# The experts' first layer split in two: 128 slots as moving columns, the last 22 slots stationary in a branch of their own

## The chip, the cores and the metric

The kernel runs on 1 core of one Trainium2 chip. The metric is the device time of one execution in microseconds (us), median of several runs.

## What is computed

960 tokens (64 clips of 15 patches) go through a patch embedding, a linear attention and a mixture of experts, in float32. The part that the change touches is the last:

```python
C = capacity(960, 8)            # 150 slots in each of the 8 experts
top1 = argmax(tokens @ gate)    # one expert for each token
dispatch = einsum('tec,th->ech', sec_mask, tokens)   # [8, 150, 512]
hmid = einsum('ech,ehi->eci', dispatch, wi)          # wi [8, 512, 2048]
hmid = gelu(hmid)
eout = einsum('eci,eih->ech', hmid, wo)              # wo [8, 2048, 512]
out  = einsum('tec,ech->th', combine_weights, eout)
```

## The kernel before

Up to about 222 us the program embeds, attends and routes the tokens; `PLAN` sets the order there, and the change leaves it alone. From there the 8 experts follow one another. Each engine has its own instruction list, written by hand, and the lists meet at semaphores.

For one expert e, TensorE (`expert`, L1115) does this:

- **First layer.** For each of WP = 4 pieces j of `wi` (a ring slot of 128 x 4 x 512 floats) it computes 4 blocks of 128 hidden units by 4 steps over the 512 inputs: 16 float32 matmuls, with 128 x 128 of the weights stationary and `xTe` (the tokens of the expert, transposed, 150 columns for the 150 slots) moving. The profile records each float32 matmul twice, so a piece is 32 records and an expert 128. After piece 1, `slots_turned` (L1103) transposes the next expert's tokens (8 records).
- ScalarE applies the gelu to each piece (`hmT`, 150 columns for each block, L676), and then splits the first 128 columns into a leading part `hm_hi` (`hm_leading`, L670); VectorE makes the remainder `hm_lo` (`hm_trailing`, L715). Both do the same to the second weight `wo`, block by block, through a ring of WB = 4 blocks (`leading`, L666, waits for `wo_used` of four blocks earlier; `trailing`, L715).
- **Second layer.** For each of 16 blocks n three matmuls of 512 columns in the fp32r format (hi x hi, hi x lo, lo x hi, `mm3`) accumulate the 128 first slots in `ps_y`.
- **The last 22 slots' second layer.** TensorE reads the expert's token count into a register (`value_load`, L1146) and, where it is over 128, runs 64 float32 matmuls with the 22 columns of `hmT` stationary and 128 columns of `wo` moving, four at a time in four column groups of 32 (`ps_o`, L1148 to L1152).
- SyncE loads the pieces of expert e + 2 into the ring of 16 slots: each piece of `wi` after `hm_ps` (its own use in the first layer), the pieces of `wo` after `rest_done` (the next expert's first matmul). VectorE combines with the residual (`combined`, L904) and GpSimd scatters the rows.

```python
for c in range(4):
    for k in range(KC):
        ins = mm(ps_h[j % 2][:, c // 2, (c % 2) * CAP:(c % 2 + 1) * CAP],
                 ring[s][:, k, c * P:(c + 1) * P], xTe[:, q, k], k == 0, k == KC - 1)
```

## Time and profile before

| | us |
|---|---|
| median of 3 runs | 474.33 (474.14 to 476.56) |
| the profiled execution: its own time | 471.71 |
| its span | 469.9 |
| first matmul of expert 0 | at 222.00 of the span |
| TensorE busy | 436.3 (93% of the span) |
| mean granted clock of TensorE | 0.979 |

All times of rows are microseconds from the start of the span. The profiled execution lies 2.6 us below the median, and 1.8 us above its own span.

### The profile page before, as it was taken

What the parts mean: (1) busy time and instruction counts of PE and PEld (TensorE: products, weight loads), DVE (VectorE), ACT (ScalarE), POOL (GpSimd) and SP (SyncE); (2) the same over time, 40 slices, a digit from 0 to 9 for tenths busy, and PEclk for the clock granted to TensorE, in tenths of its full rate; (3) what the DMA queues carried; (4) which work ended last, traced back from release to release, by engine and by line L of the source; (5) the groups of instructions that cost most, each with busy time, mean ns of one, the idle gap of its engine ahead of it and who ended that gap; (6) DMA issues with size and microseconds to landing.
All of it is one profiled execution on the core that took longest, in us unless ns stands there. A gap on an engine that the chain in (4) does not pass through costs nothing.

```text
span 469.9 us, 8074 instructions
## 1 busy us (share of the span) xinstructions
PE 436.3 (93%) x3269; PEld 372.0 (79%) x3269; DVE 259.2 (55%) x555; ACT 216.7 (46%) x364; POOL 95.2 (20%) x91
## 2 busy tenths in 40 slices
PE   1888997999999999989999999999999999999991
PEld 0466785886778777779988979899898998988981
DVE  3768963438737588873264374734637236355370
ACT  3856653544344431441373463725547146354460
POOL 1089722112201200015200047030120300301001
PEclk9999997999999999988999999999999999999997
DMA  7946171000000089815999999989899498740000
GB/s 248 272 132 174 43 216 37 1 0 1 2 1 0 2 314 399 299 53 159 315 396 404 396 404 348 394 293 349 315 348 374 144 349 304 251 161 21 1 0 28
DMA packets 46271, 93.40 MB, mean 199 GB/s; under 512 B 3410, under 2 KB 3556, under 8 KB 46229
## 3 DMA queue, kind: packets, MB, share of 16 engines
q1 hardware_dynamic: 42647, 84.49, 51.1%
q0 software_dynamic: 2592, 6.47, 4.4%
q10 hardware_dynamic: 990, 1.84, 1.2%
q8 instruction: 31, 0.51, 0.4%
q14 instruction: 11, 0.09, 0.0%
HBM read 82.57 MB, written 10.99 MB: 199 GB/s over the span
## 4 chain that ended last, share of the span: by engine, by line
PE 84%; DVE 6%; DMA 4%; SPq 2%; issue 1%; ACT 1%; POOL 0%; DVEq 0%; POOLq 0%; ACTq 0%
PE ps_s L931 33%; PE ps_p L931 26%; PE ps_t L931 22%; DMA raw<-in_w_tok 2%; SPq L427 2%; DVE stats L701 1%; PE ps_t L979 1%; DMA xs_rows<-h 1%; DMA xt<-in_x 1%; PE ps_p L1110 1%; PE ps_t L995 1%; DVE nbias L710 1%; DVE wout_lo L715 1%; DVE xT_lo L715 1%; DVE h L745 0%
## 5 line engine op out<-in xcount | busy, mean ns | idle before, releaser
L931 PE MATMUL ps_s<-xTe,ring 128*128 128x150 f32 x1024 | 134.4, 291 | 1.9 <-DVE xTe L872 1.0
L931 PEld LDWEIGHTS ps_s<-xTe,ring 128*128 128x128 f32 x1024 | 131.7, 189 | 4.2 <-issue 4.2
L715 DVE TENSOR_TENSOR wout_lo<-ring,wout_hi 128x512 fp32r<-128x512 f32 x128 | 84.2, 688 | 23.3 <-ACT wout_hi L666 22.8
L666 ACT ACTIVATE wout_hi<-ring 128x512 fp32r<-128x512 f32 x128 | 78.6, 626 | 6.2 <-PE ps_t L931 2.7
L676 ACT ACTIVATE hmT<-ps_s 128x600 f32<-128x600 f32 x32 | 21.5, 672 | 117.6 <-PE ps_s L931 117.6
L715 DVE TENSOR_TENSOR hm_lo<-hmT,hm_hi 128x512 fp32r<-128x512 f32 x32 | 22.1, 690 | 71.4 <-ACT hm_hi L670 71.4
L931 PE MATMUL ps_t<-wout_hi,hm_hi 128*128 128x512 f32 x128 | 51.6, 403 | 0.5 <-DVE wout_lo L715 0.5
L931 PE MATMUL ps_t<-wout_lo,hm_hi 128*128 128x512 f32 x128 | 50.0, 391 | 0.0
L931 PE MATMUL ps_t<-wout_hi,hm_lo 128*128 128x512 f32 x128 | 49.9, 390 | 0.0
L536 POOL DMA_INDIRECT out<-eorow,to_idx x8 | 8.1, 1016 | 151.3 <-DVE eorow L910 151.0
L931 PEld LDWEIGHTS ps_t<-wout_hi,hm_hi 128*128 128x128 f32 x128 | 24.0, 188 | 8.7 <-DVE wout_lo L715 3.4
L931 PEld LDWEIGHTS ps_t<-wout_hi,hm_lo 128*128 128x128 f32 x128 | 24.1, 188 | 5.2
L931 PEld LDWEIGHTS ps_t<-wout_lo,hm_hi 128*128 128x128 f32 x128 | 24.0, 188 | 4.2
L931 PE MATMUL ps_p<-wtok_hi,xT_hi 128*120 128x512 f32 x64 | 26.0, 407 | 0.7 <-DVE xT_lo L715 0.7
L931 PE MATMUL ps_p<-wtok_hi,xT_lo 128*120 128x512 f32 x64 | 25.3, 395 | 0.0
L931 PE MATMUL ps_p<-wtok_lo,xT_hi 128*120 128x512 f32 x64 | 25.2, 394 | 0.0
L701 DVE BATCH_NORM_STATS2 stats<-h 120x6 f32<-120x512 f32 x24 | 16.6, 693 | 7.5 <-POOL h L479 6.9
L670 ACT ACTIVATE hm_hi<-hmT 128x512 fp32r<-128x512 f32 x32 | 20.1, 627 | 0.8
L785 DVE TENSOR_TENSOR ssb<-ps_s,cst 120x480 f32<-120x480 f32 x32 | 19.2, 648 | 0.4 <-PE ps_s L931 0.3
L505 POOL DMA_INDIRECT xs_rows<-rows,dst_idx x8 | 8.1, 1010 | 51.7 <-issue 50.2
L494 POOL TENSOR_TENSOR kq<-qT,ksum 128x480 f32<-128x480 f32 x8 | 8.1, 1008 | 50.2 <-DVE qT L761 29.0
L518 POOL DMA_INDIRECT res<-h_rows,from_idx x8 | 8.3, 1043 | 48.2 <-DVE from_idx L868 46.1
(155 smaller groups left out, 713.0 us busy)
## 6 DMA issues: line engine op xcount, KB each, us to landing
ring<-in_wi SPq DMA_DIRECT2D x32, 1024.0 KB, 14.0
ring<-in_wout SPq DMA_DIRECT2D x32, 1024.0 KB, 14.3
xt<-in_x SPq DMA_DIRECT2D x8, 480.0 KB, 4.3
xs_rows<-h SPq DMA_DIRECT2D x8, 301.2 KB, 5.3
raw<-in_w_tok SPq DMA_DIRECT2D x2, 1024.0 KB, 9.0
out<-h SPq DMA_DIRECT2D x8, 240.0 KB, 8.5
h_rows<-h SPq DMA_DIRECT2D x8, 240.0 KB, 8.4
xrow<-xs_rows ACTq DMA_DIRECT2D x6, 300.0 KB, 7.6
```

The lines of the kernel that those rows point to most:

```text
L427: sp.dma_start(xs_v[e // 2, e % 2], z.rearrange("p (c d) -> p c d", c=2)).then_inc(z_out, 16)
L494: nc.gpsimd.tensor_tensor(per(kqs[g][:, m]), per(qTs[g][:, m]), ksum[:, i].unsqueeze(2).to_broadcast([P, HT // NPATCH, NPATCH]), ALU.mult) ...
L505: pool.indirect_dma_start(out=xs_dram, out_offset=bass.IndirectOffsetOnAxis(ap=dst_idx[:, i:i + 1], axis=0), in_=rows[:, i], in_offset=Non ...
L518: pool.indirect_dma_start(out=res[:, q], out_offset=None, in_=h2_dram, in_offset=bass.IndirectOffsetOnAxis(ap=from_idx[:, e:e + 1], axis=0 ...
L536: pool.indirect_dma_start(out=out, out_offset=bass.IndirectOffsetOnAxis(ap=to_idx[:, e:e + 1], axis=0), in_=eorow[:, q], in_offset=None, b ...
L666: nc.scalar.activation(wouts[0][:, n % WB], ring[s][:, n % 4], ACT.Copy).then_inc(wo_hi, 1)
L670: nc.scalar.activation(hms[0][:, 4 * j:4 * j + 4], hmT[:, 4 * j:4 * j + 4, 0:P], ACT.Copy).then_inc(hm_hi, 1)
L676: nc.scalar.activation(hmT[:, 4 * j:4 * j + 4].rearrange("p (b k) t -> p b (k t)", b=2), ps_h[j % 2][:, :, 0:2 * CAP], ACT.Gelu).then_inc( ...
L701: ins = nc.vector.bn_stats(stats[:, r, b], src[:, b * C:(b + 1) * C])
L715: return nc.vector.tensor_tensor(lo, src, hi.bitcast(F32), ALU.subtract)
L785: nc.vector.tensor_tensor(ssb[:, h].rearrange("p (m t) -> p m t", m=KC), ps_s[0:TT, h, 0:HT].rearrange("p (m t) -> p m t", m=KC), mask, AL ...
L931: return nc.tensor.matmul(o, a, b, start=first, stop=last, **kw)
```

## The change

- The first layer moves 128 columns, not 150: `ps_h` is one PSUM bank for a piece, `hmT` holds two pieces in turn (128 columns for each block), and the gelu of a piece, now 128 x 512, waits for `hm_lo` of two pieces earlier.
- The last 22 slots' first layer goes into a branch of its own, taken where the token count is over 128, between the first and the second layer. Their tokens (32 columns of `xTe`, the last 10 of them zeros) are stationary and the weights move, 512 columns at a time, for the 4 pieces in four column groups: 16 float32 matmuls into `ps_r`, 32 partitions for each piece. The register is loaded there, ahead of this branch, and serves both branches.
- In every expert, taken or not, ScalarE applies the gelu to `ps_r` (`hmR`, 128 x 512) after `leading(7)`, TensorE turns it by 4 transposes of 128 x 128 (`ps_rT`) ahead of block 6 of the second layer, and VectorE copies the result (`hmRT`, 128 x 512) after `trailing(11)`. The second branch takes `hmRT` stationary in place of `hmT`, and waits for `rest_sb`.
- `hm_leading(3)` and `hm_trailing(3)` move up by one block (after block 5, not 6).
- SyncE loads all four `wi` pieces of expert e + 2 after `rest_hm` (the first matmul of the second layer).
- VectorE clears, once, the padding of `xTe` and 32 columns of `ps_r`, after its first copy.

```diff
--- before.py
+++ after.py
@@ -290,7 +290,7 @@
         at[0] = shared
         ring = [place(f"ring{s}", [P, KC, C]) for s in range(SLOTS)]
         xrow = place("xrow", [CH, 2, 2, C])
-        xTe = place("xTe", [P, 2, KC, CAP])
+        xTe = place("xTe", [P, 2, KC, P + DH])
         end, at[0] = at[0], h2_at
         eorow = place("eorow", [P, 2, C])
         eorest = place("eorest", [P, 2, P])
@@ -300,7 +300,10 @@
         at[0] = end
         hms = halves("hm", [P, KI, P])
         wouts = halves("wout", [P, WB, C])
-        hmT = place("hmT", [P, KI, CAP])
+        hmT = place("hmT", [P, 2, 4, P])
+
+        hmR = place("hmR", [P, 4 * P])
+        hmRT = place("hmRT", [P, 4, WP, DH])
 
         ident = fst[:, 0:P]
 
@@ -308,7 +311,7 @@
         ps_p = psum("ps_p", [P, 2, 512])
         ps_t = psum("ps_t", [P, 2, 512])
         ps_s = psum("ps_s", [P, 4, 512])
-        ps_h = [ps_s[:, 0:2], ps_s[:, 2:4]]
+        ps_h, ps_r, ps_rT = [ps_s[:, 0], ps_s[:, 1]], ps_s[:, 2], ps_s[:, 3]
         ps_y, ps_o = ps_t[:, 0], ps_t[:, 1]
 
 
@@ -344,6 +347,8 @@
         counts_rdy, rank_read = sem("counts_rdy"), sem("rank_read")
         rowT_ps, rowT_sb, hm_ps, g_sb, hm_hi, hm_lo, y_sb = (sem(n) for n in (
             "rowT_ps", "rowT_sb", "hm_ps", "g_sb", "hm_hi", "hm_lo", "y_sb"))
+        pad_clear, rest_hm, rest_g, rest_T, rest_sb = (sem(n) for n in (
+            "pad_clear", "rest_hm", "rest_g", "rest_T", "rest_sb"))
         wo_hi, wo_lo, wo_used, rest_done = sem("wo_hi"), sem("wo_lo"), sem("wo_used"), sem("rest_done")
 
         block = ctx.enter_context(nc.Block())
@@ -455,7 +460,7 @@
                     e, j = 2 * (i - 1) + s // PIECES, s % PIECES
 
                     if j < WP:
-                        sp.wait_ge(hm_ps, WP * e + j + 1)
+                        sp.wait_ge(rest_hm, e + 1)
                     else:
                         sp.wait_ge(rest_done, e + 1)
                     piece(i, s)
@@ -667,15 +672,14 @@
 
                     def hm_leading(j):
                         act.wait_ge(g_sb, WP * e + j + 1)
-                        nc.scalar.activation(hms[0][:, 4 * j:4 * j + 4], hmT[:, 4 * j:4 * j + 4, 0:P],
-                                             ACT.Copy).then_inc(hm_hi, 1)
+                        nc.scalar.activation(hms[0][:, 4 * j:4 * j + 4], hmT[:, j % 2], ACT.Copy).then_inc(hm_hi, 1)
 
                     for j in range(WP):
                         leading(j)
                         act.wait_ge(hm_ps, WP * e + j + 1)
-                        nc.scalar.activation(
-                            hmT[:, 4 * j:4 * j + 4].rearrange("p (b k) t -> p b (k t)", b=2),
-                            ps_h[j % 2][:, :, 0:2 * CAP], ACT.Gelu).then_inc(g_sb, 1)
+                        if WP * e + j >= 2:
+                            act.wait_ge(hm_lo, WP * e + j - 1)
+                        nc.scalar.activation(hmT[:, j % 2].rearrange("p c t -> p (c t)"), ps_h[j % 2], ACT.Gelu).then_inc(g_sb, 1)
                         if j == 1 and i + 1 < E // 2:
 
                             if e == 0:
@@ -687,8 +691,13 @@
                             hm_leading(j)
                     for n in range(WB, BLOCKS):
                         leading(n)
-                        if n == WB + 2:
+                        if n == WB + 1:
                             hm_leading(WP - 1)
+                        if n == WB + 3:
+                            act.wait_ge(rest_hm, e + 1)
+                            if e >= 1:
+                                act.wait_ge(rest_T, e)
+                            nc.scalar.activation(hmR[:], ps_r, ACT.Gelu).then_inc(rest_g, 1)
 
 
         @block.vector
@@ -869,7 +878,9 @@
                                         ALU.min).then_inc(token_idx, 1)
 
             dve.wait_ge(row0_ps, 1)
-            nc.vector.tensor_copy(xTe[:, 0], ps_s[:, :, 0:CAP]).then_inc(rowT_sb, 1)
+            nc.vector.tensor_copy(xTe[:, 0, :, 0:CAP], ps_s[:, :, 0:CAP]).then_inc(rowT_sb, 1)
+            nc.vector.memset(xTe[:, :, :, CAP:P + DH], 0.0)
+            nc.vector.memset(ps_r[:, HT:4 * P], 0.0).then_inc(pad_clear, 1)
             for i in range(E // 2):
                 for q in range(2):
                     e = 2 * i + q
@@ -883,7 +894,7 @@
                     def hm_trailing(j):
                         dve.wait_ge(hm_hi, WP * e + j + 1)
                         part = [w[:, 4 * j:4 * j + 4] for w in hms]
-                        rest(part[1], hmT[:, 4 * j:4 * j + 4, 0:P], part[0]).then_inc(hm_lo, 1)
+                        rest(part[1], hmT[:, j % 2], part[0]).then_inc(hm_lo, 1)
 
                     for j in range(WP):
                         trailing(j)
@@ -892,12 +903,16 @@
                         if j == 1 and e + 1 < E:
 
                             dve.wait_ge(rowT_ps, e + 1)
-                            nc.vector.tensor_copy(xTe[:, 1 - q].rearrange("p (b k) t -> p b (k t)", b=2),
-                                                  ps_p[:, :, 0:2 * CAP]).then_inc(rowT_sb, 1)
+                            nc.vector.tensor_copy(xTe[:, 1 - q, :, 0:CAP].rearrange("p (b k) t -> p b k t", b=2),
+                                                  ps_p[:, :, 0:2 * CAP].rearrange("p b (k t) -> p b k t", k=2)).then_inc(rowT_sb, 1)
                     for n in range(WB, BLOCKS):
                         trailing(n)
+                        if n == WB + 1:
+                            hm_trailing(WP - 1)
+                        if n == 2 * WB + 3:
+                            dve.wait_ge(rest_T, e + 1)
+                            nc.vector.tensor_copy(hmRT[:].rearrange("p b j t -> p (b j t)"), ps_rT).then_inc(rest_sb, 1)
                         if n == WB + 2:
-                            hm_trailing(WP - 1)
                             if e == 1:
                                 tokens_of_slots()
 
@@ -1124,13 +1139,24 @@
                         pe.wait_ge(g_sb, WP * e + j - 1)
                     for c in range(4):
                         for k in range(KC):
-                            ins = mm(ps_h[j % 2][:, c // 2, (c % 2) * CAP:(c % 2 + 1) * CAP],
-                                     ring[s][:, k, c * P:(c + 1) * P], xTe[:, q, k], k == 0, k == KC - 1)
+                            ins = mm(ps_h[j % 2][:, c * P:(c + 1) * P],
+                                     ring[s][:, k, c * P:(c + 1) * P], xTe[:, q, k, 0:P], k == 0, k == KC - 1)
                             if e >= 1 and j == c == k == 0:
                                 ins.then_inc(rest_done, 1)
                     ins.then_inc(hm_ps, 1)
                     if j == 1 and e + 1 < E:
                         slots_turned(e + 1, 1 - q)
+                if e == 0:
+                    pe.wait_ge(counts_rdy, 1)
+                    pe.wait_ge(pad_clear, 1)
+                else:
+                    pe.wait_ge(rest_g, e)
+                tokens = pe.value_load(counts[0:1, e:e + 1], min_val=0, max_val=TOKENS)
+                with pe.If(tokens > P):
+                    for k in range(KC):
+                        for j in range(WP):
+                            mm(ps_r[DH * j:DH * (j + 1)], xTe[:, q, k, P:P + DH], ring[q * PIECES + j][:, k],
+                               k == 0, k == KC - 1)
                 for j in range(WP):
                     if j == 0 and e >= 1:
                         pe.wait_ge(y_sb, e)
@@ -1138,16 +1164,26 @@
                     for b in range(4):
                         n = 4 * j + b
                         pe.wait_ge(wo_lo, BLOCKS * e + n + 1)
-                        ins = mm3(ps_y, of(hms, every, n), of(wouts, every, n % WB), n == 0, n == BLOCKS - 1)
+                        if n == WB + 2:
+
+                            pe.wait_ge(rest_g, e + 1)
+                            if e >= 1:
+                                pe.wait_ge(rest_sb, e)
+                            for c in range(4):
+                                ins = nc.tensor.transpose(ps_rT[:, c * P:(c + 1) * P], hmR[:, c * P:(c + 1) * P], ident)
+                            ins.then_inc(rest_T, 1)
+                        first = mm(ps_y, hms[0][:, n], wouts[0][:, n % WB], n == 0, False)
+                        if n == 0:
+                            first.then_inc(rest_hm, 1)
+                        mm(ps_y, hms[0][:, n], wouts[1][:, n % WB], False, False)
+                        ins = mm(ps_y, hms[1][:, n], wouts[0][:, n % WB], False, n == BLOCKS - 1)
                         ins.then_inc(wo_used, 1)
 
-                if e == 0:
-                    pe.wait_ge(counts_rdy, 1)
-                tokens = pe.value_load(counts[0:1, e:e + 1], min_val=0, max_val=TOKENS)
+                pe.wait_ge(rest_sb, e + 1)
                 with pe.If(tokens > P):
                     for n in range(BLOCKS):
                         for c in range(KC):
-                            mm(ps_o[DH * c:DH * c + REST, 0:P], hmT[:, n, P:CAP],
+                            mm(ps_o[DH * c:DH * c + REST, 0:P], hmRT[:, n % 4, n // 4, 0:REST],
                                ring[q * PIECES + WP + n // 4][:, n % 4, c * P:(c + 1) * P],
                                n == 0, n == BLOCKS - 1)
 
```

Where TensorE stands between the two layers (expert 0; `ring_112` to `ring_115` are the pieces of `wi`). Before:

```order
L931 MATMUL ps_s<-xTe,ring_115 128x150 [waits g_sb,slot_in3]
L931 MATMUL ps_s<-xTe,ring_115 128x150 x15
L931 MATMUL ps_t<-wout_hi,hm_hi 128x512 [waits wo_lo,hm_lo]
L931 MATMUL ps_t<-wout_lo,hm_hi 128x512
```

And now (four of the sixteen `32x512` rows):

```order
L946 MATMUL ps_s<-xTe,ring_115 128x128 [waits g_sb,slot_in3]
L946 MATMUL ps_s<-xTe,ring_115 128x128 x15
L1154 TENSOR_LOAD counts [waits pad_clear,counts_rdy]
L1154 ISA x2
L1155 COMPARE_AND_BRANCH
L946 MATMUL ps_s<-ring_112,xTe 32x512
L946 MATMUL ps_s<-ring_113,xTe 32x512
L946 MATMUL ps_s<-ring_114,xTe 32x512
L946 MATMUL ps_s<-ring_115,xTe 32x512
```

The load of the register, two instructions on it, a branch and 16 matmuls have moved in between the layers; the end of an expert keeps only its branch.

Where ScalarE stands in the second layer (the middle experts alike; `ring_117` and `ring_118` are pieces of `wo`). Before:

```order
L676 ACTIVATE hmT<-ps_s 128x600 [waits hm_ps]
L666 ACTIVATE wout_hi<-ring_117 128x512 [waits wo_used,slot_in5]
L666 ACTIVATE wout_hi<-ring_117 128x512 [waits wo_used] x2
L670 ACTIVATE hm_hi<-hmT 128x512 [waits g_sb]
L666 ACTIVATE wout_hi<-ring_117 128x512 [waits wo_used]
L666 ACTIVATE wout_hi<-ring_118 128x512 [waits wo_used,slot_in6]
```

And now:

```order
L682 ACTIVATE hmT<-ps_s 128x512 [waits hm_lo,hm_ps]
L671 ACTIVATE wout_hi<-ring_117 128x512 [waits wo_used,slot_in5]
L671 ACTIVATE wout_hi<-ring_117 128x512 [waits wo_used]
L675 ACTIVATE hm_hi<-hmT 128x512 [waits g_sb]
L671 ACTIVATE wout_hi<-ring_117 128x512 [waits wo_used] x2
L700 ACTIVATE hmR<-ps_s 128x512 [waits rest_T,rest_hm]
L671 ACTIVATE wout_hi<-ring_118 128x512 [waits wo_used,slot_in6]
```

The split of the last gelu piece stands one block earlier, and the gelu of the last slots has come in after block 7. TensorE asks for it ahead of block 6, where it stands now so:

```order
L1173 MATMUL ps_s<-fst,hmR 128x128 [waits rest_g,wo_lo]
L1173 MATMUL ps_s<-fst,hmR 128x128 x3
L946 MATMUL ps_t<-wout_hi,hm_hi 128x512
```

Four transposes stand where block 6 followed block 5 at once.

## Rows read from the trace of the kernel before

**Rows 1.** The page: the chain that ended last, by line.

```profile
PE ps_s L931 33%; PE ps_p L931 26%; PE ps_t L931 22%; DMA raw<-in_w_tok 2%; SPq L427 2%; DVE stats L701 1%; PE ps_t L979 1%; DMA xs_rows<-h 1%; DMA xt<-in_x 1%; PE ps_p L1110 1%; PE ps_t L995 1%; DVE nbias L710 1%; DVE wout_lo L715 1%; DVE xT_lo L715 1%; DVE h L745 0%
```

**Rows 2.** Timeline of TensorE, expert 0's first layer: start, length, what, count.

```profile
222.00 8.43 PE L931 MATMUL ps_s<-xTe,ring 128*128 128x150 f32 x64 [0.96 <-DVE xTe L872]
230.27 0.68 PE L1110 MATMUL ps_p<-fst,xrow 75*128 75x75 f32 x8
230.79 8.40 PE L931 MATMUL ps_s<-xTe,ring 128*128 128x150 f32 x64
238.92 0.49 PE L931 MATMUL ps_t<-wout_hi,hm_hi 128*128 128x512 f32 x1
```

**Rows 3.** Timeline of TensorE, one gate product; and the gate's records by tile.

```profile
185.78 1.00 PE L931 MATMUL ps_p<-gsb,t2T 128*120 128x8 f32 x8
...
L931 PE MATMUL ps_p<-gsb,t2T x64: 173/249/369, 171.1 to 209.5; 128*120 128x8 f32 x64
```

**Rows 4.** Timeline of TensorE, the branch of expert 4; last row: all experts, grouped.

```profile
364.52 0.39 PE L931 MATMUL ps_t<-wout_hi,hm_lo 128*128 128x512 f32 x1
364.84 3.69 PE L931 MATMUL ps_t<-ring,hmT 128*22 128x128 f32 x128
368.46 0.78 PE L931 MATMUL ps_s<-xTe,ring 128*128 128x150 f32 x4
...
L931 PE MATMUL ps_t<-ring,hmT 128*22 128x128 f32 x384 | 11.1, 273 | 0.0
```

**Rows 5.** Timeline of TensorE, four column groups of 480 columns, and what follows.

```profile
106.20 1.01 PE L931 MATMUL ps_p<-kq,cst 128*32 128x480 f32 x8
107.14 0.53 PE L979 MATMUL ps_t<-fst,xt 120*128 120x120 f32 x3
```

**Rows 6.** TensorE's queue at the end of expert 1 (first two rows), of all experts (third).

```profile
L1146 PEldq TENSOR_LOAD <-counts x1: 333/333/333, 278.5 to 278.5; - x1
L1147 PEldq COMPARE_BRANCH  x1: 345/345/345, 279.2 to 279.2; - x1
...
L1147 PEldq COMPARE_BRANCH  x8: 65/332/812, 250.0 to 455.8; - x8
```

**Rows 7.** Timeline of TensorE, the ends of experts 1 and 0.

```profile
279.39 0.39 PE L931 MATMUL ps_t<-wout_hi,hm_lo 128*128 128x512 f32 x1
279.71 0.49 PE L931 MATMUL ps_s<-xTe,ring 128*128 128x150 f32 x2
...
249.93 0.39 PE L931 MATMUL ps_t<-wout_hi,hm_lo 128*128 128x512 f32 x1
250.88 0.88 PE L931 MATMUL ps_s<-xTe,ring 128*128 128x150 f32 x5 [0.56 <-issue]
```

**Rows 8.** Timeline of ScalarE, expert 3, start of the second layer.

```profile
326.37 1.94 ACT L666 ACTIVATE wout_hi<-ring 128x512 fp32r<-128x512 f32 x3
328.22 0.62 ACT L670 ACTIVATE hm_hi<-hmT 128x512 fp32r<-128x512 f32 x1
328.74 2.29 ACT L666 ACTIVATE wout_hi<-ring 128x512 fp32r<-128x512 f32 x4
```

**Rows 9.** Timeline of VectorE and TensorE, expert 3, around block 7; TensorE in expert 1.

```profile
328.95 0.69 DVE L715 TENSOR_TENSOR hm_lo<-hmT,hm_hi 128x512 fp32r<-128x512 f32 x1
...
329.52 0.39 PE L931 MATMUL ps_t<-wout_hi,hm_hi 128*128 128x512 f32 x1
...
329.98 0.39 PE L931 MATMUL ps_t<-wout_hi,hm_lo 128*128 128x512 f32 x1
330.30 0.50 PE L931 MATMUL ps_t<-wout_hi,hm_hi 128*128 128x512 f32 x1
...
273.35 0.50 PE L931 MATMUL ps_t<-wout_hi,hm_hi 128*128 128x512 f32 x1 [0.50 <-DVE wout_lo L715]
```

**Rows 10.** Timeline of SyncE's queue, and the page's transfers of `wi`.

```profile
259.94 9.98 SPq L433 DMA_DIRECT2D ring<-in_wi  x4
...
ring<-in_wi SPq DMA_DIRECT2D x32, 1024.0 KB, 14.0
```

## Prediction

> **What bounds the kernel now.** I read the page's chain of waits first: the time is TensorE's, and the largest entry is the line that writes `ps_s`, 33% of the span, first of all the experts' first layer [rows 1]. From 222 us to 460 us the experts run as one row of TensorE work. So a term counts only where it lengthens or shortens that row. I then read TensorE's timeline for one expert, its own sequencer (register load and branch), and at last ScalarE and VectorE in the second layer, since they feed it there.
>
> In the first layer [rows 2] 64 records start between 222.00 and 230.27, 129 ns each, and 64 between 230.79 and 238.92, 127 ns each: mean 128.1 ns for 150 moving columns. Block 0 of the second layer starts right behind. The reader is to see there that nothing else is waited for: the first layer is bound by TensorE alone.
>
> The second branch is taken by three experts of eight: 384 records, 128 for one expert [rows 4]. The token counts don't depend on the change, so the new branch is taken by the same three.
>
> **A. The first layer, 1024 records of 128 columns: -15.5 us.** Two prices could bound a record. The moving columns: in the branch [rows 4] 128 records are 32 passes of four column groups, each pass 128 columns; (3.69 - 0.27) / 31 = 110 ns a pass. The loading of the stationary 128 x 128: where only 8 columns move, as in the gate product, it alone is left [rows 3]; less its last record (0.25) the 8 take 0.75, so 107 ns a step with 120 columns loaded. For 128 that makes up to 114 ns. I take 113, the larger of the two since one overlaps the other. 1024 x (128.1 - 113) = 15.5. The ends: 109 ns, were the load hidden (19.6), and no gain, were neither the bound.
>
> The Trainium skill ("TensorE: Matmul & The Clock Gate", LDWEIGHTS) gives a load as its columns divided by 1.2, an estimated 100 ns for 120 columns and 107 for 128. The gate shows 107 for 120, so the trace is slower than the rule. By the rule the moving columns would bound the layer and the total below would be 4 us lower, which is the first rival.
>
> **B. Register load and branch between the layers, five experts that skip: +4.7 us.** In expert 1 [rows 6, 7] the load starts at 278.5, the branch at 279.2 and takes 0.345, and the next matmul starts at 279.71: 1.2 us, so 0.85 plus the branch. The load starts while four second-layer matmuls of 0.227 are still to start, so its lead over the next start is 1.1 us and it costs almost nothing there. The same number of records of 0.113 makes a lead of 0.55, and block 0 starts only 0.03 behind the last record, not 0.11 [rows 2], so 0.45 of lead is left: late by 0.40 plus the branch. Skipped branches took between 0.32 and 0.81 [rows 6]; I take 0.53. 5 x 0.93 = 4.7. The ends: 0 (sequencer far enough ahead) and 6.
>
> **C. The new branch itself, three experts: +12.3 us.** A taken branch is short (0.07, the low end of [rows 6]), so the entry is late by 0.4. The body is 16 matmuls, so 32 records, in 8 passes of 512 columns. Four times the 110 ns of rows 4 is 0.44 a pass; 8 x 0.44 = 3.5. The upper end: two passes of 480 columns took 0.94 with the change of form on both sides [rows 5], 0.50 for 512, 4.0 in all. Going into the narrow form costs 0.09 (364.52 to 364.84 against 0.227) and coming back as much again [rows 4]: 0.2. 3 x (0.4 + 3.5 + 0.2) = 12.3; ends 11.5 and 14.
>
> The skill ("TensorEngine Tiling (Array Packing)", Key Properties) says that changing the tiling mode drains the engine, which speaks against a second narrow stretch. The trace agrees that there is a price, the 0.09 either way just used; six changes of form more come to about 0.6 us, already in C.
>
> **D. The end of each expert: -1.4 us.** The branch there no longer needs a load. By B's terms the five skips are late by 0.85 + 0.53 - 1.1 = 0.28 each now (0.09 in expert 1, 0.72 in expert 0, [rows 7]). Without the 0.65 of load and register work they hide behind the last matmuls. 5 x 0.28 = 1.4.
>
> **E. Four transposes in all eight experts: +3.5 us.** They are 128 columns wide, 110 ns each as in A: 8 x 4 x 0.11.
>
> **F. Block 6 waits for the gelu of the last slots: +2.0 us.** In expert 3 ScalarE starts three blocks of `wout_hi` at 326.37, the split at 328.22 and the next blocks at 328.74, about 0.52 apart when it doesn't wait [rows 8]. With the split one block earlier (327.54), block 6 is at 328.06, block 7 at 328.58, and the gelu runs from 329.10 for 0.6 to 329.70. TensorE is ready for it at 329.52 [rows 9] and can start at 329.76: late by 0.24, eight times. Ends 0 and 3. TensorE's own delays ahead of block 0 don't help, as `leading(4)` waits for block 0.
>
> **G. VectorE: -0.4 us.** The insertion of `hm_trailing(3)` (0.69, [rows 9]) makes blocks 7 and 8 late now: block 7 starts 0.32 after the matmul before it, not 0.227, and a start after a wait loses another 0.1 (0.50 against 0.39), some 0.2 for an expert. The 0.7 us of E and F cover that. But the copy of `hmRT` after `trailing(11)`, about 0.68, falls in the later half, where VectorE is only 0.4 ahead by then: 0.12 late plus 0.1 for the start, so 0.2 comes back. The seven small index steps of expert 1, which make it wait till 273.35 [rows 9], are covered: -0.4. Ends -1 and +4.
>
> **Costed at nothing.** `wi` transfers: they were issued from 259.94 on for expert 3 and take a median of 14.0 to land [rows 10]; now they go at block 0 of expert 1, near 267, and are wanted after 308. The cover is over 20 us, and would be gone only if a transfer took 40. The gelu of 512 columns and its new wait for `hm_lo` of two pieces back lie inside the 3.6 us that a piece takes TensorE. VectorE's two clears follow the copy that TensorE waits for.
>
> **Sum.** -15.5 + 4.7 + 12.3 - 1.4 + 3.5 + 2.0 - 0.4 = +5.2. The profiled execution took 471.7, so 476.9 on its terms; the median of the runs is 474.3, and I forecast **479.5**. Half a per cent, about what a measurement of this kernel can tell, is 2.4 us.
>
> **Rivals.**
> 1. *The load of the stationary side is hidden and the first layer runs at 109 ns.* 1024 x 4 ns = 4.1 less: 475.4. For it: 107 ns includes a longer first step. Against: a load of 120 columns alone already takes nearly that. Chance 0.17.
> 2. *Not slower: the sequencer runs far enough ahead in the first layer.* Place: load and branch between the layers. Price: all of B and the 0.4 of C, 5.9 in all: 473.6. It decides from a lead of about 1.3 us, 12 records of 0.113. For it: the new jump passes over a quarter of the old one's matmuls. Against: at each end of an expert the load starts just four matmuls ahead. Chance 0.12.
> 3. *The second layer turns bound by VectorE and ScalarE.* Copy and gelu push the whole ring of 4 blocks back, 0.5 an expert more: +4, 483.5. For it: VectorE takes 0.69 for a block of 0.68. Chance 0.08.
> 4. *Four streams of 512 float32 columns don't run side by side*, two at a time: 10.5 more, 490. Against: rows 5, four groups of 480 at once. Chance 0.04.
> 5. *The first layer doesn't shorten at all*, being bound by something of fixed length: 495. Chance 0.04.
>
> My forecast has 0.55. Alone its terms give 475 to 484. Rivals 1 and 2 are at the lower end, 3 at the upper, so the range is 473.0 to 485.5; left out are rivals 4 and 5 and the case of 1 and 2 together (469.5). Faster by over 0.5% (under 472.0) needs both 1 and 2, or one of them with F gone: 0.09. Within 0.5%: most of 1 and 2 and a little of the forecast's low side, 0.23. Slower: 0.68.
>
> **What the profile would show.** A: first-layer records 113 ns apart, 14.5 us for 128 and not 16.4. B: a gap on TensorE of 0.7 to 1.2 us ahead of block 0 in five experts. C: 32 records over 3.5 us in experts 4, 5 and 7. D: expert ends without a gap. E, F: 0.44 us of transposes before block 6, behind a gap of a quarter of a microsecond released by ScalarE. G: one late block near 12. The forecast is wrong if the records stand at 109, if the gap of B is missing, or if `wout_lo` releases many blocks.

## The result and the profile after

| | before | changed |
|---|---|---|
| median, us | 474.28 (4 runs) | 480.76 (477.94 to 482.56, 4 runs) |
| profiled execution, span | 469.9 | 480.8 |
| first matmul of expert 0 | 222.00 | 228.18 |
| from there to TensorE's last instruction | 238.0 | 242.7 |
| ratio to before | | 1.0123, 95% interval 1.0074 to 1.0173 |

Measured once more with 12 runs (e1 below) the ratio is 1.0091, interval 1.0050 to 1.0131. The changed kernel is slower by about 1%.

The profiled execution lies 10.9 us above before, of which 6.2 us come ahead of expert 0, where the change has put nothing. Over all profiles taken here expert 0 starts anywhere from 222.0 to 228.8 us, in the kernel before and its variants (222.0 to 227.6) as in the changed one's (222.2 to 228.8). Of the 6.2 us, 5.1 are there already at 26.2 us: the 512-column matmuls of the token product start 0.43 us apart till then and 0.23 apart from 26.6 on, and before they started 0.23 apart from 20.0 on. That this is the lower clock is an inference, as the profile's clock row shows no change in this stretch. So I compare from expert 0's first matmul on.

The timeline of TensorE in the changed kernel, expert 0, to be read beside [rows 2]:

```profile
228.18 7.38 PE L946 MATMUL ps_s<-xTe,ring 128*128 128x128 f32 x64 [0.97 <-DVE xTe L881]
235.40 0.69 PE L1125 MATMUL ps_p<-fst,xrow 75*128 75x75 f32 x8
235.93 7.35 PE L946 MATMUL ps_s<-xTe,ring 128*128 128x128 f32 x64
243.03 0.48 PE L946 MATMUL ps_t<-wout_hi,hm_hi 128*128 128x512 f32 x1
```

64 records now take 7.22 and 7.10 us from start to start, 112 ns each, where they took 128.1. Block 0 still starts at once behind them, though a register load and a skipped branch stand between. Expert 1's rows of the sequencer say why: the load starts at 268.0 and the branch at 268.7, well ahead of block 0 at 269.89.

```profile
L1154 PEldq TENSOR_LOAD <-counts x1: 312/312/312, 268.0 to 268.0; - x1
L1155 PEldq COMPARE_BRANCH  x1: 227/227/227, 268.7 to 268.7; - x1
...
269.89 0.48 PE L946 MATMUL ps_t<-wout_hi,hm_hi 128*128 128x512 f32 x1
```

The new branch where it is taken (expert 4), and the transposes in expert 3:

```profile
355.93 0.61 PE L946 MATMUL ps_s<-xTe,ring 128*128 128x128 f32 x4
356.47 3.64 PE L946 MATMUL ps_s<-ring,xTe 128*32 128x512 f32 x32
360.04 0.50 PE L946 MATMUL ps_t<-wout_hi,hm_hi 128*128 128x512 f32 x1
...
333.43 0.63 PE L1173 MATMUL ps_s<-fst,hmR 128*128 128x128 f32 x4
333.81 0.47 PE L946 MATMUL ps_t<-wout_hi,hm_hi 128*128 128x512 f32 x1
```

And the row that nobody had in the sum, the end of expert 2:

```profile
309.08 0.39 PE L946 MATMUL ps_t<-wout_hi,hm_lo 128*128 128x512 f32 x1
312.49 0.68 PE L946 MATMUL ps_s<-xTe,ring 128*128 128x128 f32 x4 [3.02 <-issue]
...
L1183 PEldq COMPARE_BRANCH  x1: 4136/4136/4136, 308.2 to 308.2; - x1
```

The branch that skips the last slots' second layer took 4.1 us here. Before, the longest took 0.81 [rows 6]. TensorE stood still for 3 us, and for 3.4 us of the next expert the granted clock was on its lower level (the stretch of expert 3 has 0.94 in the table below, all others 1.00):

```profile
core 0: us, PE busy (x) PEld busy (x) DVE busy (x) ACT busy (x) POOL busy (x), PEclk, DMA share, GB/s
228.18:255.11 26.93, 26.81 (x188) 24.19 (x189) 14.01 (x23) 14.61 (x25) 3.48 (x5) 1.00 0.99 343
255.11:282.42 27.31, 26.94 (x189) 23.94 (x188) 15.36 (x30) 14.61 (x25) 4.12 (x4) 1.00 1.05 400
282.42:312.49 30.07, 26.95 (x188) 24.03 (x189) 16.01 (x26) 14.61 (x25) 8.57 (x8) 1.00 1.05 396
312.49:341.01 28.52, 28.45 (x188) 25.82 (x189) 15.00 (x24) 14.61 (x25) 3.97 (x4) 0.94 0.95 333
```

In the second layer the gap ahead of the transposes is the first cost (0.51 to 0.66 us after the matmul before them in experts 0 and 1, 0.46 to 0.48 in the others, where 0.23 is the normal step); the second is block 12, 0.38 to 0.41 behind the matmul before it in all eight (expert 3 here):

```profile
337.79 0.39 PE L946 MATMUL ps_t<-wout_hi,hm_lo 128*128 128x512 f32 x1
338.18 0.47 PE L946 MATMUL ps_t<-wout_hi,hm_hi 128*128 128x512 f32 x1
```

The account of the experts' stretch, 242.7 - 238.0 = +4.7:

| | us |
|---|---|
| first layer, 1024 records of 112 instead of 128.1 ns | -16.5 |
| the new branch taken, 3 x 3.75 (last first-layer record to block 0, less 0.03) | +11.2 |
| second layer, block 0 to block 15, eight experts (91.2 against 85.1) | +6.1 |
| ends of the skipping experts, late by 3.5 in all, not 1.5 | +2.0 |
| expert 3's first layer at the lower clock | +1.6 |
| expert 4's first layer, a gap in it | +0.4 |
| sum | +4.8 |

### The profile page after: what moved, and what is told of

It reads as the page before. It is cut to its first block, busy times and chain, and to the rows that moved or that the text cites. A ratio compares the mean times of both kernels' runs of the same rounds, so it can differ in the third digit from the quotient of the medians.

```text
span 480.8 us, 8402 instructions
## 1 busy us (share of the span) xinstructions
PE 443.2 (92%) x3397; PEld 365.4 (76%) x3397; DVE 263.4 (55%) x565; ACT 217.1 (45%) x372; POOL 94.6 (20%) x91
## 4 chain that ended last, share of the span: by engine, by line
PE 84%; DVE 5%; DMA 4%; issue 2%; SPq 2%; ACT 1%; POOL 0%; DVEq 0%; POOLq 0%; ACTq 0%
PE ps_s L946 31%; PE ps_p L946 27%; PE ps_t L946 22%; DMA raw<-in_w_tok 2%; SPq L432 1%; DVE stats L710 1%; PE ps_t L994 1%; DMA xs_rows<-h 1%; PE ps_s L1173 1%; DMA xt<-in_x 1%; PE ps_p L1125 1%; DVE nbias L719 1%; PE ps_t L1010 1%; DVE xT_lo L724 0%; DVE h L754 0%
## 5 line engine op out<-in xcount | busy, mean ns | idle before, releaser
L946 PE MATMUL ps_s<-xTe,ring 128*128 128x128 f32 x1024 | 119.4, 278 | 4.3 <-issue 3.3
L946 PEld LDWEIGHTS ps_s<-xTe,ring 128*128 128x128 f32 x1024 | 117.4, 194 | 6.2 <-issue 5.9
L682 ACT ACTIVATE hmT<-ps_s 128x512 f32<-128x512 f32 x32 | 19.1, 597 | 106.9 <-PE ps_s L946 106.9
L946 PE MATMUL ps_p<-wtok_hi,xT_hi 128*120 128x512 f32 x64 | 27.1, 424 | 0.7 <-DVE xT_lo L724 0.7
L482 POOL TENSOR_TENSOR h<-h,bcst 120x512 f32<-120x512 f32 x8 | 10.3, 1291 | 36.0 <-ACT h L562 36.0
```

What stands on the lines that cost most here:

```text
L482: nc.gpsimd.tensor_tensor(h2[:, i], h2[:, i], bcst[:, 0], ALU.mult).then_inc(h_mul, 1)
L682: nc.scalar.activation(hmT[:, j % 2].rearrange("p c t -> p (c t)"), ps_h[j % 2], ACT.Gelu).then_inc(g_sb, 1)
L946: return nc.tensor.matmul(o, a, b, start=first, stop=last, **kw)
```

## The experiments

Two things stood open: where the long branch comes from, and whether the trace's account holds when each part is taken out. "Experts' stretch" below is from expert 0's first matmul to TensorE's last transposition, 238.0 before.

**e1: the changed kernel, again.** No edit.

> The changed kernel itself, once more. Its first profile had expert 0's first matmul 6.2 us later than before (the granted clock of the front was another one), and 242.7 us of experts against 238.0. Theory (the change costs in the experts alone): the front varies from one execution to the next and has nothing to do with the change, the experts' stretch stands at 241 to 243 us again, and the ratio to before is 1.008 to 1.013. Rival (the change moves the front too): expert 0 starts over 3 us later than in before again.

Measured: 479.46 median of 12 runs against 474.56, ratio 1.0091 (1.0050 to 1.0131); experts' stretch 242.65; expert 0 at 226.8. The stretch is the same to 0.1 us. A branch of 1.0 us stands at the end of expert 1 again and one of 4.3 at expert 2, so the long branch belongs to this code and isn't chance. The late start came again by 4.8 us; but e10 shows a start of 222.2 in the changed code (with 96 instructions more) and e12 one of 227.6 in the old. The profiles alone don't clear the front: four of the five of the old code start by 223.2, eight of the nine of the changed code only after 224. The stretch explains 4.6 of the 4.9 us between the medians.

**e2: the kernel before, wi issued together.**

```diff
-                        sp.wait_ge(hm_ps, WP * e + j + 1)
+                        sp.wait_ge(hm_ps, WP * e + WP)
```

> The kernel before, with the four wi pieces of expert e + 2 issued together at the end of the first layer, as the change does it. In the changed profile the skipped branch at the end of expert 1 took 1.20 us and of expert 2 4.14 us (before: 0.35 and 0.81). Theory (the jump's instructions are fetched behind the wi transfers, which now lie over the end of the expert): branches of over 1 us in experts 1 or 2 here too, and 1 to 4 us more than before. Rival (the long branches come from the changed code, its place or length, or from chance): all skipped branches stay under 0.9 us and the time is that of before within 1 us.

Measured: ratio 1.0007 (0.9962 to 1.0053), stretch 238.8, branches of 1.09 (expert 0), 0.35 and 0.71. Moving the transfers costs 0.75 us in the trace and makes no branch of 4 us. As the cause by itself this theory is refuted.

**e3: the changed kernel, wi later.**

```diff
-                        sp.wait_ge(rest_hm, e + 1)
+                        sp.wait_ge(rest_done, e + 1)
```

> The changed kernel, with the wi pieces issued only after the end of the expert (rest_done), so that none is in flight at the branch that skips. Theory (fetch behind transfers): skipped branches at the ends of experts 1 and 2 back under 0.9 us, 2 to 4 us less than the changed kernel. Rival (code or chance): the branch of expert 2 still over 1 us at least, no gain over 1 us. If wi comes too late now, TensorE waits for slots in the first layer: a loss, and visible as a DMA wait.

Measured: 481.03 (6 runs), ratio 1.0116; stretch 242.4; the branches of experts 1 and 2 still 1.16 and 4.11. This doesn't decide as I meant it to: all eight pieces now went out together at the start of expert 2, and the queues still moved about 400 GB/s when the branch began (333 in the mean over it). No DMA wait appeared in the first layer.

**e5: a quarter of each load.** The changed kernel, where from expert 2 on only a quarter of each piece is loaded (the rest of the weights are stale).

```diff
-                sp.dma_start(ring[s][:], src).then_inc(slot_in[s], 16)
+                if i >= 1:
+                    sp.dma_start(ring[s][:, 0:1], src[:, 0:1]).then_inc(slot_in[s], 16)
+                else:
+                    sp.dma_start(ring[s][:], src).then_inc(slot_in[s], 16)
```

> The changed kernel, in which only a quarter of each ring piece is loaded from expert 2 on (the rest of a piece is what an earlier expert left, so the experts from 2 on compute with wrong weights). The instructions and waits are the same, the transfers are idle at the end of expert 2. In all changed profiles the skipping branch there took 4.1 to 4.3 us, with an instruction packet of 16384 bytes fetched inside it while the transfers ran at 400 GB/s. Theory (the jump waits for its instructions, and these behind the transfers): the branch of expert 2 takes under 1.5 us, the clock dip after it is gone, the experts' stretch is 4 us shorter. Rival (the position of the jump target alone, the fetch takes that long in any case): the branch still over 3 us.

The branch of expert 2 and the engines during it:

```profile
L1186 PEldq COMPARE_BRANCH  x1: 2108/2108/2108, 304.4 to 304.4; - x1
...
304.40:306.60 2.20, 1.29 (x6) 0.75 (x4) 0.00 (x0) 0.00 (x0) 0.00 (x0) 1.00 0.00 0
```

2.1 us with the transfers idle (a single run), against 4.1 to 4.3 with them at 400 GB/s: neither expectation in full. About half of the long branch is there without any transfer, the other half comes from them. Expert 1's branch fell to 0.42 from 1.0 to 1.2, the clock stayed up, and the stretch is 238.4, 4.2 us less than in e1.

**e6: the code shifted.** 32 one-column matmuls (128 instructions) ahead of the first real one.

```diff
+                        if b == 0:
+                            for _ in range(32):
+                                mm(ps_p[0:DH, bank[step, i], 0:1], vec[:, 0:1].to_broadcast([P, DH]),
+                                   raw[0][:, 0, 0:1], True, True)
```

> The changed kernel with 32 more one-column matmuls (128 records' worth of instructions) on TensorE at the very start, where it waits for weights, so that every later jump lies elsewhere against the 16384-byte packets in which instructions come. Theory (the long branch needs a target that has not been fetched): the branch of expert 2 goes back under 1 us, or another one becomes long; the experts' stretch changes by 3 to 5 us. Rival (the transfers alone decide): expert 2's branch stays at 4 us.

```profile
252.26 0.39 PE L946 MATMUL ps_t<-wout_hi,hm_lo 128*128 128x512 f32 x1
257.40 0.98 PE L946 MATMUL ps_s<-xTe,ring 128*128 128x128 f32 x3 [4.75 <-issue]
...
L1187 PEldq COMPARE_BRANCH  x1: 5877/5877/5877, 251.4 to 251.4; - x1
```

Expert 2's branch went back to 0.31, and expert 0's took 5.9 us instead; 485.77 median, ratio 1.0206, stretch 249.4 (with a further gap of 3.3 us inside expert 2's first layer). The same work and the same transfers, with the code 128 instructions further on. So place and transfers both matter. The reading that fits both is that TensorE waits for instructions that have not been fetched, and that full queues lengthen the wait. The instruction queue supports it. In the changed kernel's profile it moves 33 packets (0.54 MB, so 16 KB each), and one of them goes inside the long branch of expert 2; with idle queues it goes just ahead of the branch. The changed kernel from 309.9 to 310.0 us, then e5 from 304.2 to 304.3:

```profile
q8 instruction: 1, 0.02, 59.3%
...
q8 instruction: 1, 0.02, 59.2%
```

The branches end at 312.3 and 306.5, both 2.3 to 2.4 us behind that packet. The same holds for the long waits of e1, e3, e4, e6, e9 and e10, and for the kernel before's own branches of 0.75 and 0.81 us: each ends 2.2 to 2.5 us after such a packet. What the transfers add is the time until the packet goes: 1.7 us after the branch began in the changed kernel and 3.4 in e6, against 0.2 ahead of it in e5. The view doesn't name the engine that a packet is for; that it is TensorE's is inferred from this regularity.

The Trainium skill ("Runtime: NRT & Kernel Launch", Instruction fetch mechanics) says the same of a jump: prefetch is sequential in blocks of 16 KiB, 256 instructions each, and a branch to a place outside the two-page window has to wait for its page. The trace agrees in kind, with branches of 2.1 us on idle queues and 4.1 to 5.9 on full ones. The same section of the Trainium skill calls the crossing of a block mostly hidden; e9 and e10 below show stops of 2.0 to 3.8 us in straight code that look like such crossings, and there the measurement decides.

**e7: the kernel before on 128 columns.** The first layer of the last 22 slots is left out, nothing else changes.

```diff
-                            ins = mm(ps_h[j % 2][:, c // 2, (c % 2) * CAP:(c % 2 + 1) * CAP],
-                                     ring[s][:, k, c * P:(c + 1) * P], xTe[:, q, k], k == 0, k == KC - 1)
+                            ins = mm(ps_h[j % 2][:, c // 2, (c % 2) * CAP:(c % 2) * CAP + P],
+                                     ring[s][:, k, c * P:(c + 1) * P], xTe[:, q, k, 0:P], k == 0, k == KC - 1)
```

> The kernel before, with the first layer on 128 columns alone and nothing else changed (the last 22 slots' first layer is left out). Theory (term A, the stationary load bounds the record at 112 ns): experts' stretch 16 to 17 us shorter than 238.0, records 112 ns apart. Rival (the moving columns bound it): 109 ns, 19 us shorter.

```profile
222.10 7.38 PE L931 MATMUL ps_s<-xTe,ring 128*128 128x128 f32 x64 [0.97 <-DVE xTe L872]
229.32 0.69 PE L1110 MATMUL ps_p<-fst,xrow 75*128 75x75 f32 x8
```

(229.32 - 222.10) / 64 = 113 ns with the first, longer step, 112 from there on. Stretch 222.6, 15.4 less; a gap of 1.4 us in expert 2's first layer, new against before, hides the rest of the 16.5. Ratio 0.9637 (0.9557 to 0.9717). The size of term A holds by itself. Expert 0's first layer takes 14.86 us to block 0 with nothing between the layers, and 14.85 in the changed kernel with load and skipped branch there: those two cost nothing.

**e11: the changed kernel without the new branch** (the last slots' first layer is not computed).

```diff
-                with pe.If(tokens > P):
-                    for k in range(KC):
-                        for j in range(WP):
-                            mm(ps_r[DH * j:DH * (j + 1)], xTe[:, q, k, P:P + DH], ring[q * PIECES + j][:, k],
-                               k == 0, k == KC - 1)
```

> The changed kernel with the first branch left out (the last 22 slots' first layer is not computed; gelu, transposes and the second branch stay). Theory (term C as the changed trace shows it: 3.75 us in each of experts 4, 5 and 7, 11.2 in all, nothing in the five others): from block 0 of expert 4 to block 0 of expert 5 is 3.7 us shorter, likewise the other two, and no gap of another kind takes its place. Rival (the register load costs time of its own in the five others): their first layers end earlier too, by over 0.1 us each.

Measured between the blocks 0 of the experts, against e1: from expert 3 to 4 27.7 against 31.2, 4 to 5 30.6 against 34.4, 6 to 7 26.3 against 30.0, 10.9 us in all; from 5 to 6, where neither takes it, 30.6 and 30.7, and expert 0's first layer ends at the same place to 0.01 us. Block 0 of experts 3 and 4 here, then in e1:

```profile
325.73 0.48 PE L946 MATMUL ps_t<-wout_hi,hm_hi 128*128 128x512 f32 x1
353.44 0.48 PE L946 MATMUL ps_t<-wout_hi,hm_hi 128*128 128x512 f32 x1
...
327.46 0.48 PE L946 MATMUL ps_t<-wout_hi,hm_hi 128*128 128x512 f32 x1
358.62 0.50 PE L946 MATMUL ps_t<-wout_hi,hm_hi 128*128 128x512 f32 x1
```

Term C holds (a single run), and the skipped branch costs nothing where it isn't taken; the register load is still in this kernel, so of the load it says nothing (e7 does). Stretch 228.0, 14.6 less in all. The rest of the 14.6 comes from the code's place: the long branch is gone (none over 0.62 us at an expert's end) and the clock dip behind it, while new stops lengthen expert 2's first layer by 1.7 us and expert 4's by 0.8.

**e4: the transposes ahead of block 8.**

```diff
-                        if n == WB + 2:
+                        if n == WB + 4:
```

> The changed kernel, with the four transposes ahead of block 8 in place of block 6. Theory (term F, they wait for ScalarE's gelu): the gap of 0.28 us and its start loss vanish, 8 x 0.3 = 2 to 3 us less. Rival (the ring of four blocks is the bound in any case, VectorE and ScalarE are late elsewhere): the wait moves to another block and the gain is under 1 us.

Measured: 477.46 against 474.56, ratio 1.0045 (1.0009 to 1.0081). Block 0 to block 15 takes 11.02 us and not 11.38: 0.35 for an expert (none in expert 1), 2.4 us in all. The gap for the gelu is gone, and the small one around blocks 6 and 7 is back, 0.2. Stretch 239.2, 3.5 less than e1: 2.4 is this, and 1.6 the clock, which stayed up here although expert 2's branch took 4.14 us once more. A stop in expert 4's first layer, 1.3 us against 0.3 in e1, takes 0.9 back.

**e9 and e10: e4 with the code shifted by 28 and by 24 matmuls.** The edit is e6's, with the other count, on e4.

> The changed kernel with the transposes ahead of block 8, and 28 one-column matmuls (112 instructions) more on TensorE at the very start. Counted along TensorE's instructions in units of 256 (16384 bytes), the skipping branches that took 4 us and more stood at places 187 to 205 of their unit, those of 0.8 to 1.2 at 4 to 22, 0.4 to 0.8 at 229 to 246, all others took 0.32; with 112 more the five stand at 171, 116, 61, 6 and 95. Theory (the place against the fetched unit makes a branch long): no branch over 1.3 us, experts' stretch 235 to 236 us against 238.0 of before and 239.2 with the long branch; 0.5 to 1.3% faster than before. Rival (the places are chance): a branch of over 2 us somewhere, experts' stretch 239 or more.

> The same with 24 such matmuls (96 instructions): the five skipping branches stand at 155, 100, 45, 246 and 79. Theory: expert 3's takes 0.4 to 0.9 us, the others 0.32, experts' stretch 235 to 236 us. Rival: a branch of over 2 us.

All eight branches of e9 at the ends of experts:

```profile
L1187 PEldq COMPARE_BRANCH  x8: 65/316/344, 249.6 to 464.5; - x8
```

and TensorE right behind the end of expert 0:

```profile
250.69 1.05 PE L946 MATMUL ps_s<-xTe,ring 128*128 128x128 f32 x8
255.44 2.93 PE L946 MATMUL ps_s<-xTe,ring 128*128 128x128 f32 x12 [3.71 <-issue]
```

The branches came out nearly as forecast, none over 0.34 us in e9; in e10 expert 3's took 1.1, over the 0.4 to 0.9 forecast. The time didn't: 480.64 (e9, ratio 1.0122), 475.22 (e10, ratio 1.0029, 0.9989 to 1.0068), stretches 245.2 and 241.6. TensorE now stops eight records behind the jump, for 3.8 us, and once more in expert 2, for 2.4 (e10: 3.1 and 2.0). The wait has moved from the branch into the straight code after it, so my theory of places missed the cost. The stops move with the code. The first layer of expert 2 up to its stop, in e6 (shift 32), e9 (28) and e10 (24):

```profile
286.97 3.29 PE L946 MATMUL ps_s<-xTe,ring 128*128 128x128 f32 x28
...
284.27 4.18 PE L946 MATMUL ps_s<-xTe,ring 128*128 128x128 f32 x36
...
280.55 5.07 PE L946 MATMUL ps_s<-xTe,ring 128*128 128x128 f32 x44
```

28, 36 and 44 records, and behind expert 0's end none (the long branch itself, e6), 8 (e9) and 16 (e10): 16 instructions less of shift, two for a record, are 8 records more before the stop. So the stop stands at a fixed instruction place, whether a branch is there or not. By the places that the two expectations give, all four stops of e9 and e10 lie 187 or 188 instructions into a unit of 256, as the crossing of a fetched block would. Behind expert 0's end TensorE goes on 5.8 to 6.0 us after that branch began in all three, so it looks as if the jump starts the fetch, and what lies between only hides a part of it. The lower clock behind the stops costs another 4.4 us in e9 and 1.7 in e10. Without stops and clock both stretches would be 234.5, near what I had forecast (an estimate: 245.2 and 241.6 less the excess of these first layers over 14.77 us, and in e10 less the 0.2 at expert 3's end). Shifting the code by these amounts moves the wait and doesn't remove it.

**e8: two arms, 150 columns or 128.** The kernel before, with the whole first layer written twice, and the count loaded one expert ahead.

Its main added lines (`first_layer(width)` is the old loop with that many columns):

```diff
+                with pe.If(tokens <= P):
+                    first_layer(P)
+                with pe.Else():
+                    first_layer(CAP)
+                if e + 1 < E:
+                    tokens_of.append(pe.value_load(counts[0:1, e + 1:e + 2], min_val=0, max_val=TOKENS))
```

> The kernel before, with the first layer in two arms: 150 columns where the token count is over 128, 128 columns otherwise; the count is loaded between the layers of the expert before. No transposes, no second gelu, no copy. Theory (the price of the change lies in its branch and its transposes, not in shorter columns): five experts 2.06 us shorter each, 10.3 in all, less what the jumps cost: 0 to 4 us; 5 to 10 us faster than before, ratio 0.98 to 0.99. Rival (jumps over 256 instructions wait for their instructions more often): a branch of over 1 us in most experts, and no gain over 2 us.

```profile
PE ps_s L931 <- issue: 12.4, 5, 5.8
PE ps_t L931 <- issue: 6.2, 2, 4.8
```

Among TensorE's waits (total, times, longest), 18.6 us are "issue", time in which it waited for nothing but its own instructions; branches of 6.1, 3.7, 3.4 and 3.2 us stand there, and seven in all took over 1 us. Median 487.49, ratio 1.0236 (1.0167 to 1.0305), stretch 253.3. The 10.3 us of shorter columns are lost twice over. The rival was right.

**e12: the kernel before with the load between the layers.** The three lines of the register load move from behind the second layer to ahead of it.

> The kernel before, with the register load moved from the end of an expert to between its two layers, as the change has it, and nothing else. In the changed profile the load started 1.9 us ahead of the second layer and no gap stood there. Theory: no gap between the layers here either (block 0 starts 0.03 us behind the last first-layer record), and the ends of the five skipping experts, late by 1.5 us in all before, are late by under 0.5, unless a branch waits for its instructions; experts' stretch 236.5 to 237.5. Rival (the lateness at the ends is the branch's own fetch, not the load): the ends stay late by 1 us or more.

Measured: ratio 1.0016 (0.9979 to 1.0054), stretch 237.7. No gap between the layers, as in the changed kernel. The five ends are late by 0.9 us in all, not 1.5 and not under 0.5: three are now on time, and experts 0 and 2 keep 0.36 and 0.52 behind branches of 1.3 and 1.5 us. Expert 2's first layer has a stop of its own that adds 0.4, so the stretch lies just above the 236.5 to 237.5 expected. Both sides have a share: the load's part is gone, the fetch's part stays. It is too small for the clocked runs to tell.

## Why the prediction was right, and which steps missed

The forecast was 479.5 in a range of 473.0 to 485.5, with 0.68 on slower; measured were 480.8 and, with more runs, 479.5. In the experts' stretch the sum said +5.2, the trace +4.7. The size of the parts A, C and E to G was about right; that the total came out so near was luck, as the end of this section says. The steps, one by one:

- **A (-15.5), near**, measured -16.5: 112 ns, one below what I took; rival 1's 109 didn't come. That the stationary load sets the step is argued and not shown: 112 lies between the 110 of 128 moving columns in the branch and the 114 scaled up from the gate's 107, and no run here changes the loaded columns alone.
- **B (+4.7), wrong.** The step that failed is "the same number of records makes a lead of 0.55". The load started 1.9 us ahead of block 0, some 17 records of 0.112, not 5; so the branch of 0.2 to 0.4 us was over well before. The lead isn't a fixed number of records: in the second layer it was 5 matmuls of 0.227. Why the queue holds more of the first layer's float32 records stays open. This part was rival 2's, which had its chance of 0.12.
- **C (+12.3), mis-sized by the same error**: measured 11.2. The 0.4 for a late entry wasn't there (0.09); body and both changes of form were 3.57 us to block 0, near the 3.5 and 0.2 given.
- **D (-1.4), wrong in sign**: +2.0. Experts 0, 3 and 6 end without a gap, as forecast; experts 1 and 2 end 0.3 and 3.2 us late. The step that failed took the skipped branch to be 0.32 to 0.81 us whatever the code around it. By e1, e5 and e6 it depends on whether its instructions are there, and in this code expert 2's are not. The clock's 1.6 us that followed were in no term.
- **E, F, G (+5.1), near**: +6.1. The transposes start 0.23 to 0.28 us late (0.24 forecast; 0.43 in expert 1) and take 0.38 (0.44 forecast), block 12 is late by 0.16 and 0.09 more at the start (0.22 forecast), the old gap at blocks 7 and 8 is gone. The first block after the transposes is another 0.1 late, which I had left out.
- **Costed at nothing**: transfers of `wi`, the shorter gelu and the clears: no wait for a slot anywhere in the stretch.

So the total is near because B and D missed by 4.7 down and 3.4 up, with 1.6 of clock and 1.0 each of A, C and E to G around them: luck, not understanding. That the change isn't faster doesn't hang on it: 11.2 for three taken branches and 6.1 in the second layer eat the 16.5 of the shorter columns by themselves, and in e5, with half of the long branch and the clock dip gone, the stretch is 238.4 against 238.0. But that leaves it even. That it is slower by more than half a per cent comes from the long branch and the clock behind it, which no term and no rival of the forecast had; with D as forecast and all else as measured (B at 0) the sum would have been -0.6.

No version tried here that computes everything beats the kernel before: e2, e4, e10 and e12 are within half a per cent of it.

## What to carry to other kernels

Price a cut in columns against everything unconditional that pays for it: here 16.5 us were gained over eight experts, but gelu, transposes and copy run in all eight, while the case they serve comes up in three. A branch over much straight code on a busy engine has no fixed price; it takes what the fetch of its instructions takes, here 0.3 to 6.1 us, so an edit that only shifts instructions can move the time by more than a per cent. Before trusting a difference of one per cent in such a kernel, read the branches and the "issue" gaps in both traces.

## What the runs showed of the hardware that I had not expected

- A skipped branch of 0.3 us took 2.1 us with idle transfers and 4.1 to 4.3 us with the queues at 400 GB/s, at the same place in the code (e5 against e1, e3 and e4); 128 instructions elsewhere it took 0.31, and another 5.9 (e6). Where a wait was long, it ended 2.2 to 2.5 us after a packet of the instruction queue, with idle transfers too; full queues delay the packet.
- The same wait comes in straight code, eight records behind a short branch: 3.8 us (e9). It stays at one instruction place: each 16 instructions less of shift put 8 more records ahead of it (e6, e9, e10).
- TensorE's sequencer ran 1.9 us ahead in the float32 first layer and 1.1 us ahead in the fp32r second layer.
- A float32 matmul record with 128 columns loaded and 128 moving takes 112 ns; with 150 moving 128 ns.
- After a stop of some 3 us the granted clock fell to its lower level for 3.4 us in the changed kernel (twice) and in e3, and not in e4 with the same stop.
